# Attention gathers: POOL waits at every twelfth of 832 transfers until its latest one has landed

## The chip, the core and the metric

The kernel runs on one core of a Trainium2 chip. The core has five engines with a queue of their own each: TensorE (PE, matrix products), VectorE (DVE), ScalarE (ACT), GpSimd (POOL) and SyncE (SP). They meet only through semaphores. Transfers between the device's memory (HBM) and the core's own are issued from SP's, ACT's or POOL's queue and done by 16 DMA engines. The metric is the time of one execution on the device in microseconds; lower is better.

## What is computed

A graph layer stack on x [6250, 256] with 106,250 edges, sorted by destination: two hypergraph convolutions, an LSTM over the nodes, an attention over the edges (here), and a mixture of experts. The change touches the attention alone, which the reference writes, for each of 8 heads, as

```python
h = x @ W_h
s_dst = h @ a_h[:d]
s_src = h @ a_h[d:]
logits = jax.nn.leaky_relu(s_dst[e0] + s_src[e1], NEG_SLOPE)
m = jax.ops.segment_max(logits, e0, num_segments=n)
ex = jnp.exp(logits - m[e0])
denom = jax.ops.segment_sum(ex, e0, num_segments=n) + EPS
alpha = ex / denom[e0]
return jax.ops.segment_sum(alpha[:, None] * h[e1], e0, num_segments=n)
```

and then `x = x + _L1_gnn_ref(_layernorm(x, axis=-1), edge_index, L1_gnn_W, L1_gnn_a)`. The rows h[e1] of an edge's other end lie anywhere in the table and have to be gathered.

## The kernel before

The kernel is a list of stages, one after the other. Each stage is a block in which every engine has its own program; all engines meet at its end, and then the next stage begins. Four **row passes** (`stage_row_pass`, named s1 to s4) come first, then the LSTM's sweeps, a stage over the nodes that writes the table `h_t` (256 values and 8 scores for each node, 264 columns), then the attention (`stage_attention`), then the routing and the experts.

**Tiles and rounds.** The edges are padded to 106,496 and cut into NT = 832 tiles of 128. A tile's rows are fetched by one indirect transfer: POOL issues it with 128 row numbers from `ids`, and 128 rows of 264 float32 numbers land in one slot of `at_rows`. Sixteen tiles (TIT) make a round, of which there are 52 (NIT); eight tiles (JT) make a group, 104 in all. `at_rows` has room for RB = 4 rounds, that is AHEAD = 64 tiles, and tile t uses slot t % 64. There are four semaphores `rows_in`, one for each round's slots; every transfer adds 16 to the one of its slot when it has landed.

**POOL** has nothing in this stage but the 832 gathers, written out one after the other (line 1995). Ahead of every fourth it waits for `summed`, which PE raises when the tiles are summed that used these slots 64 tiles before. There is no other wait.

**ACT** opens a round's preparation in `prepare`: it waits until all 16 transfers of the round have landed and copies their scores to `at_zc` (line 2007). PE turns that (line 2337, `at_ps_z`), DVE adds the scores of the destinations, and a chain of scans, transposes and copies over DVE, PE and ACT takes the running maxima and the exponentials. It ends with ACT writing the weights into the round's slots (line 2022). The steps of the preparation of round n + 1 and round n + 2 are written between the 16 tiles of round n, in all three queues.

**DVE** multiplies four tiles at a time by their weights (line 2210), makes the one-hot matrices of the destinations (line 2217), and finishes each group. **PE** multiplies one-hot by rows (line 2400) and adds the tiles of a group in `at_part`. **SP** loads what the preparation needs of the edges' own scores (`at_own`, `at_cut`), and stores and loads 128 rows of x for each group. The stage opens with work that its rounds do not have: DVE fills in the maxima of the destinations, and SP moves them out and in again.

**The row passes** gather too, from tables of 256 columns, with line 557. There, `paced` gathers have a wait like this one at every twelfth (BURST = 12):

```python
                    if paced(j) and (before + 1) % BURST == 0:
                        pool.wait_ge(rows_in[before // JT % R], 16 * JT * (before // JT // R) + 16 * (before % JT + 1))
```

Of the kernel before, what the change touches and what calls it, by code (L numbers as in the profile page):

```python
# [28 lines left out]
TIT = 16  # L29
# [34 lines left out]
BURST = 12  # L64
# [1753 lines left out]
def stage_attention(nc, cst, io, table, x2, to, acc):  # L1818
# [9 lines left out]
    AHEAD = RB * TIT  # L1828
# [3 lines left out]
    with ExitStack() as ctx:  # L1832
# [44 lines left out]
        rows_in = [m.sem(f"at_rows_in{i}") for i in range(RB)]  # L1877
# [111 lines left out]
        @block.gpsimd  # L1989
        def _(pool):  # L1990
            for t in range(NT):
                if t % G4 == 0:
                    pool.wait_ge(summed, t + G4)
                    pool.sem_inc(issue, 1)
                pool.indirect_dma_start(rows[:, t % AHEAD, :], None, table,  # L1995
                                        bass.IndirectOffsetOnAxis(cst["ids"][:, t:t + 1], 0)
                                        ).then_inc(rows_in[t % AHEAD // TIT], 16)
# [1110 lines left out]
```

## Time and profile before

| | us |
|---|---|
| median of 3 runs | 5805.88 |
| lowest and highest | 5800.66 and 5807.05 |
| the profiled execution | 5810.5 |
| its span, first to last instruction | 5808.8 |
| attention, first gather to the next stage's first load | 4172.7 to 5287.5 |

The trace is of one execution. Each engine's row tells how long its instructions took, and for the idle time before an instruction what ended it: another engine's instruction, a transfer that landed ("DMA"), or "issue", where the engine waited for nothing that the trace shows. A gather's duration on POOL is the time in which POOL writes its descriptors; the rows themselves arrive later, and the time to landing is counted from the start of the issue. The granted TensorE clock is a share of full speed.

### The profile page before, as it was taken

The page shows a single profiled execution, that of the slowest core. Times are in us where ns is not written, and L with a number is a line of the kernel's source. Part 1 is how long each engine was busy: PE and PEld are TensorE (multiplying, and loading weights), DVE is VectorE, ACT ScalarE, POOL GpSimd, SP SyncE. Part 2 cuts the span into 40 slices and gives each one's busy share as a digit, 9 for nine tenths or more (in the row PEclk, how much of TensorE's full clock was granted, in tenths as well). Part 3 has the DMA queues.
Part 4 walks back from the last instruction along what each step waited for, and adds up shares of the span by engine and source line. Part 5 has one row for each costly group of instructions (what it writes and reads, how often), then busy time and mean ns, then how long its engine had stood idle before and what let it go on. Part 6 is the DMA issues. An engine that isn't in the chain of part 4 may idle for free. (4 is left out here: it accounts for less than half of the span.)

```text
span 5808.8 us, 71099 instructions
## 1 busy us (share of the span) xinstructions
PE 4226.6 (73%) x19994; PEld 3444.5 (59%) x19994; DVE 2699.3 (46%) x6935; ACT 1516.8 (26%) x3308; POOL 3368.6 (58%) x3423
## 2 busy tenths in 40 slices
PE   2614667758999588876888689996456666666598
PEld 2413446647778476665666589994344444444487
DVE  7713443333333212115555422226577777776444
ACT  1002222223333233222333344333311111112243
POOL 5777776656666566656666401112577777772555
PEclk8767778879999799898999899998778877776699
DMA  7912224455555455546767503600655555554355
GB/s 269 297 41 61 72 73 141 136 170 157 166 171 171 150 171 172 163 141 208 212 203 213 177 33 102 174 0 23 175 160 141 143 141 142 141 143 131 96 93 88
DMA packets 524369, 822.33 MB, mean 142 GB/s; under 512 B 92586, under 2 KB 428835, under 8 KB 520523
## 3 DMA queue, kind: packets, MB, share of 16 engines
q0 software_dynamic: 158784, 367.62, 24.3%
q1 hardware_dynamic: 269235, 331.42, 18.2%
q10 hardware_dynamic: 96056, 120.04, 6.4%
q8 instruction: 103, 1.69, 0.1%
q14 instruction: 191, 1.56, 0.1%
HBM read 658.73 MB, written 198.82 MB: 148 GB/s over the span
## 5 line engine op out<-in xcount | busy, mean ns | idle before, releaser
L557 POOL DMA_INDIRECT acc<-table,ids x1296 | 1266.2, 977 | 704.6 <-issue 372.9
L1102 PE MATMUL s_part<-acc 128*128 128x257 f32 x3456 | 977.0, 436 | 507.5 <-DMA acc<-table,ids 313.7
L1120 PE MATMUL s_part<-both_halves,s_ring 128*128 128x512 f32 x3598 | 915.3, 408 | 318.4 <-ACT s_ring L660 318.4
L1102 PEld LDWEIGHTS s_part<-acc 128*128 128x128 f32 x3456 | 738.5, 221 | 672.4 <-DMA acc<-table,ids 342.7
L1120 PEld LDWEIGHTS s_part<-both_halves,s_ring 128*128 128x128 f32 x3598 | 695.9, 196 | 477.1 <-issue 309.4
L1995 POOL DMA_INDIRECT at_rows<-h_t,ids x832 | 815.5, 980 | 260.9 <-issue 247.8
L660 ACT ACTIVATE s_ring<-acc 128x896 fp32r<-128x896 bf16 x514 | 455.4, 939 | 524.7 <-DMA acc<-counted 260.3
L2400 PE MATMUL at_part<-at_rows,at_onehot 128*128 128x264 f32 x1664 | 571.6, 470 | 4.0 <-DVE at_onehot L2217 4.0
L695 ACT ACTIVATE acc<-s_part 128x257 f32<-128x257 f32 (+1 forms) x312 | 138.9, 446 | 1579.8 <-PE s_part L1085 870.2
L557 POOL DMA_INDIRECT acc<-xn_d,ids x432 | 435.5, 1008 | 181.3 <-issue 127.7
L574 POOL DMA_INDIRECT counted<-acc,s_place x416 | 425.5, 1023 | 126.8 <-issue 126.5
L1593 POOL COPY acc<-h 128x125 f32 x160 | 66.5, 427 | 588.0 <-DVE h L1621 588.0
L767 DVE TENSOR_TENSOR acc<-acc 128x256 f32<-128x256 f32 x96 | 41.0, 427 | 763.0 <-ACT acc L695 649.2
L2400 PEld LDWEIGHTS at_part<-at_rows,at_onehot 128*128 128x128 f32 x1664 | 350.0, 231 | 65.5 <-issue 11.8
L832 DVE TENSOR_TENSOR acc<-s_fixed,rel 128x1024 f32<-128x1024 f32 x216 | 263.8, 1222 | 150.5 <-ACT acc L695 145.7
L1120 PE MATMUL s_part<-both_halves,acc_counts 128*128 128x512 f32 x1106 | 282.4, 397 | 1.2 <-ACT acc_counts L660 1.2
L916 DVE TENSOR_TENSOR acc<-acc 128x896 f32<-128x896 bf16 (+1 forms) x144 | 158.7, 1102 | 267.0 <-DMA acc<-counted 249.0
L779 DVE TENSOR_SCALAR s_inv<-acc 128x1 f32<-128x1 f32 x216 | 33.0, 153 | 534.3 <-ACT acc L695 532.3
L2826 POOL DMA_INDIRECT out<-ex_y,ex_ids x112 | 180.3, 1609 | 163.0 <-DMA out<-ex_y,ex_ids 105.1
L2210 DVE TENSOR_TENSOR at_rows<-at_rows,at_ps_w 128x1024 f32<-128x1024 f32 x208 | 250.6, 1205 | 39.9 <-issue 39.3
L1120 PEld LDWEIGHTS s_part<-both_halves,acc_counts 128*128 128x128 f32 x1106 | 205.7, 188 | 45.2 <-ACT acc_counts L660 1.6
L1538 PE MATMUL sw_ps<-xs,wih 128*128 x1600 | 189.3, 277 | 1.2 <-PEq L1494 1.2
(424 smaller groups left out, 6578.8 us busy)
## 6 DMA issues: line engine op xcount, KB each, us to landing
acc<-counted SPq DMA_DIRECT2D x672, 224.0 KB, 3.7
xs_d<-blank SPq DMA_DIRECT2D x38, 1032.0 KB, 14.1
counted<-in_x ACTq DMA_DIRECT2D x24, 1568.0 KB, 11.1
table<-acc ACTq DMA_DIRECT2D x214, 128.0 KB, 2.6
acc<-table,ids POOLq DMA_INDIRECT x1299, 3.0
both_halves<-table SPq DMA_DIRECT2D x21, 896.0 KB, 12.1
ex_x<-xs_d SPq DMA_DIRECT2D x60, 258.0 KB, 3.3
at_rows<-h_t,ids POOLq DMA_INDIRECT x832, 2.9
```

The costliest lines, as they stand in the source:

```text
L557: pool.indirect_dma_start(rows[:, j % R, k, 0:D], None, table[0:NP_, :], bass.IndirectOffsetOnAxis(cst["ids"][:, t:t + 1], 0)).then_inc(ro ...
L574: pool.indirect_dma_start(cst["counted_flat"], bass.IndirectOffsetOnAxis(place[:, q, k:k + 1], 0), times_out[:, q, k:k + 1], None, bounds_ ...
L660: act.activation(chunk(n).bitcast(F32R), staged[:, n % CR, :], ACT.Copy).then_inc(widened, 1)
L832: dve.tensor_tensor(onehot[:, j % OG], iota.unsqueeze(1).to_broadcast([P, JT, P]), cst["rel"][:, 1, JT * g:JT * g + JT].unsqueeze(2).to_br ...
L916: dve.tensor_tensor(sums, before, staged[:, n % CR, :], ALU.add).then_inc(a_summed, 2 if c == 1 else 1)
L1102: ins = pe.matmul(part[i % 4][:, 0:D + 1], onehot[:, k % OG, t, :], rows[:, k % R, t, 0:D + 1], start=False, stop=(t == JT - 1))
L1120: ins = pe.matmul(part[i % 4][:], chunk(n)[:, b * P:(b + 1) * P].bitcast(F32R), both[:, c * BG + b].bitcast(F32R), start=(c == 0 and b == ...
L1538: pe.matmul(ps[u][half][:, q * C:(q + 1) * C], wih[:, kk, col:col + P], xs[:, kk, bass.ds(step, 1), :].rearrange("p a c -> p (a c)"), star ...
L1995: pool.indirect_dma_start(rows[:, t % AHEAD, :], None, table, bass.IndirectOffsetOnAxis(cst["ids"][:, t:t + 1], 0)).then_inc(rows_in[t % A ...
L2210: dve.tensor_tensor(rv[:, :, 0:D].rearrange("p t (h d) -> p t h d", h=H8), rv[:, :, 0:D].rearrange("p t (h d) -> p t h d", h=H8), ps_w[:, ...
L2400: ins = pe.matmul(part[k][:, 0:W], onehot[:, t, :], row, start=(t % JT == 0), stop=False)
L2826: pool.indirect_dma_start(out, bass.IndirectOffsetOnAxis(ids[u][:, c:c + 1], 0), y[u][:, c, :], None, compute_op=ALU.add).then_inc(added[u ...
```

## The change

One wait is added to POOL's program of the attention. Ahead of gathers t = 12, 24, 36 and so on, POOL waits until the semaphore of the slot of gather t - 1 has the value that it gets when that gather and all others before it on this semaphore have landed. The other engines' programs are the same, and so is the order of POOL's gathers. The number 12 is that of the row passes.

```diff
@@ -1992,6 +1992,8 @@
                 if t % G4 == 0:
                     pool.wait_ge(summed, t + G4)
                     pool.sem_inc(issue, 1)
+                if t and t % BURST == 0:
+                    pool.wait_ge(rows_in[(t - 1) % AHEAD // TIT], 16 * TIT * ((t - 1) // AHEAD) + 16 * ((t - 1) % TIT + 1))
                 pool.indirect_dma_start(rows[:, t % AHEAD, :], None, table,
                                         bass.IndirectOffsetOnAxis(cst["ids"][:, t:t + 1], 0)
                                         ).then_inc(rows_in[t % AHEAD // TIT], 16)
```

## Rows read from the trace of the kernel before

**Rows 1.** The page: span, and busy time of each engine.

```profile
span 5808.8 us, 71099 instructions
PE 4226.6 (73%) x19994; PEld 3444.5 (59%) x19994; DVE 2699.3 (46%) x6935; ACT 1516.8 (26%) x3308; POOL 3368.6 (58%) x3423
```

**Rows 2.** The source line of the gathers: duration min/median/max, idle before, landing.

```profile
L1995 POOL DMA_INDIRECT at_rows<-h_t,ids x832: 950/957/1986, 4172.7 to 5240.3; - x167
...
  issue: 247.8, 813
  PEq L2324: 7.7, 1
  PE at_part L2400: 5.5, 18
...
DMA to landing us min/median/max: 2.7/2.9/5.1
L1995 POOL DMA_INDIRECT at_rows<-h_t,ids x832 | 815.5, 980 | 260.9 <-issue 247.8 <-PEq L2324 7.7 <-PE at_part L2400 5.5
```

**Rows 3.** Groups of POOL, 4300 to 5200 us: busy, mean ns | idle before.

```profile
L1995 POOL DMA_INDIRECT at_rows<-h_t,ids x704 | 687.0, 976 | 214.4 <-issue 209.9 <-PE at_part L2400 4.6
```

**Rows 4.** POOL in order of time: start, duration, what, idle before and releaser.

```profile
4699.98 0.96 POOL L1995 DMA_INDIRECT at_rows<-h_t,ids  x1 [0.31 <-issue]
4701.24 0.96 POOL L1995 DMA_INDIRECT at_rows<-h_t,ids  x1 [0.30 <-issue]
```

**Rows 5.** Busy time of each engine in stretches: columns in the first row.

```profile
core 0: us, PE busy (x) PEld busy (x) DVE busy (x) ACT busy (x) POOL busy (x), PEclk, DMA share, GB/s
1800.00:2350.00 550.00, 441.70 (x1818) 361.35 (x1817) 126.15 (x292) 163.41 (x239) 338.79 (x347) 0.89 0.54 165
2800.00:3300.00 500.00, 409.72 (x1749) 335.01 (x1748) 277.92 (x768) 161.80 (x309) 306.63 (x317) 0.91 0.69 206
4172.00:4253.00 81.00, 8.85 (x30) 5.08 (x31) 59.15 (x113) 3.73 (x12) 62.35 (x60) 0.50 0.80 211
4300.00:5200.00 900.00, 624.73 (x2322) 432.12 (x2320) 688.22 (x1919) 103.80 (x402) 685.87 (x704) 0.80 0.53 142
```

**Rows 6.** Waits of ACT, 4300 to 5200 us: total, times, longest.

```profile
ACT at_zc L2007 <- DMA at_rows<-h_t,ids: 135.5, 40, 4.7
ACT at_rows L2022 <- PE at_ps_w L2366: 106.4, 44, 4.1
```

**Rows 7.** In order of time, the last gather and its round's first instruction.

```profile
5240.30 1.17 POOL L1995 DMA_INDIRECT at_rows<-h_t,ids  x1 [0.30 <-issue]
5245.19 0.31 ACT L2007 ACTIVATE at_zc<-at_rows 128x128 f32<-128x128 f32 x1 [5.70 <-DMA at_rows<-h_t,ids]
```

**Rows 8.** In order of time, the next stage's first load and POOL's next work.

```profile
5287.46 0.42 SPq L2482 DMA_DIRECT2D rw<-in_rw  x1
...
5328.48 1.01 POOL L2501 DMA_INDIRECT xs_d<-ro_f,ro_pos  x1 [87.02 <-DVE ro_pos L2709]
```

**Rows 9.** POOL in order of time in a row pass, around a wait.

```profile
2314.93 0.95 POOL L557 DMA_INDIRECT acc<-table,ids  x1 [0.30 <-issue]
2316.19 0.95 POOL L557 DMA_INDIRECT acc<-table,ids  x1 [0.30 <-issue]
2319.20 0.95 POOL L557 DMA_INDIRECT acc<-table,ids  x1 [2.06 <-DMA acc<-table,ids]
2320.45 0.95 POOL L557 DMA_INDIRECT acc<-table,ids  x1 [0.30 <-issue]
```

**Rows 10.** The source line of the row passes' gathers, the same columns.

```profile
L557 POOL DMA_INDIRECT acc<-table,ids x1296: 945/949/2742, 1252.7 to 3288.3; - x186
...
  DMA acc<-table,ids: 316.6, 98
  DMA acc<-xn_d,ids: 48.1, 18
...
DMA to landing us min/median/max: 2.7/3.0/13.0
```

**Rows 11.** Waits of POOL, first 1800 to 2350 us, then 2800 to 3300 us.

```profile
POOL acc L557 <- DMA acc<-table,ids: 68.9, 25, 4.6
...
POOL acc L557 <- DMA acc<-table,ids: 89.8, 25, 6.1
```

**Rows 12.** DMA issues, 4172 to 4252 us: times, and median us to landing.

```profile
at_rows<-h_t,ids POOLq DMA_INDIRECT x59, 3.4
```

**Rows 13.** In order of time: the first round's last gather and its first instruction.

```profile
4195.20 0.99 POOL L1995 DMA_INDIRECT at_rows<-h_t,ids  x1 [0.30 <-issue]
...
4202.37 0.31 ACT L2007 ACTIVATE at_zc<-at_rows 128x128 f32<-128x128 f32 x1 [40.44 <-DMA at_rows<-h_t,ids]
```

**Rows 14.** In order of time: gathers t = 63 and 64.

```profile
4257.28 0.95 POOL L1995 DMA_INDIRECT at_rows<-h_t,ids  x1 [0.31 <-issue]
4258.66 1.05 POOL L1995 DMA_INDIRECT at_rows<-h_t,ids  x1 [0.43 <-issue]
```

## The prediction

> **What bounds the kernel now.** I read first the page's busy times and the two execution times [rows 1], to have the scale: 5808.8 us of span, 5810.5 us for that execution, 5805.88 us for the median of the three runs. The page alone says nothing of one stage, so the second view is the source line of the changed instruction [rows 2]. It has 832 gathers on POOL, from 4172.7 to 5240.3 us, 18% of the span. POOL's idle time ahead of them is 247.8 us in 813 pieces of 0.30 us, of which no other engine is the cause, and 5.5 us that fall to PE. The 87.02 us before POOL's next work after the last gather belong to the next stage.
>
> The third view is the list of groups for the steady stretch 4300 to 5200 us [rows 3]: 704 gathers of 976 ns with 214.4 us of idle time between them. 687.0 + 214.4 = 901.4 us, the whole stretch. So one gather starts every 1.28 us (1.26 us where no gather is long [rows 4]), whatever the others do. The fourth is the table of engines for the same stretch [rows 5]: DVE 688.22 of 900 us, PE 624.73, the 16 DMA engines 0.53 of their time. The fifth is what ACT waits for [rows 6]: 40 times, for 135.5 us in all, at_zc waits for a gather to land. That instruction opens the preparation of a round of 16 tiles, and PE's transposes stand behind it in PE's one queue. I read these together: **POOL's rate of issue sets the pace**, the consumers are ready some 3.4 us early in most rounds, and the landing latency itself is hidden, because POOL never asks for it.
>
> At the end of the stage the last gather starts at 5240.30 us, its round's at_zc starts at 5245.19 [rows 7], and the next stage's first loads are issued at 5287.46 us [rows 8]. The stages follow each other with a barrier, so what the last gather loses arrives at the end of the kernel in full.
>
> **The change, part by part.** Nothing is removed or moved. A wait is added ahead of gather t = 12, 24, ... 828, that is 828 / 12 = 69 waits. The semaphore's target is 16 for each gather of that slot of the ring up to t - 1, all of them, so it is met only when gather t - 1 has landed, and all before it in its slot. The quickest landing in this stage takes 2.7 us from its issue [rows 2] and the next gather would start after 1.28, so the wait is never met in advance. What stands behind it on POOL are only the further gathers. Who waits for these is ACT's at_zc, and behind it PE and DVE. SP and ACT get no instruction, and their own DMAs hang on the consumers' progress, thus come later by the same amount.
>
> The price of one wait is the idle time before the waiting gather less the 0.30 us that stand there now. The same kind of wait stands in the row passes (line 557, also at every twelfth gather), and there it can be read. In [rows 9] the twelfth gather of a burst starts at 2316.19, the next at 2319.20 us with 2.06 us of idle time. The quickest landing of that line is also 2.7 us [rows 10]; 0.95 + 2.06 = 3.01, so from landing to the next start some 0.3 us pass. The eleven gathers behind it are 1.25 us apart, as before it: nothing is caught up.
>
> For the typical wait in attention I take its own landing, median 2.9 us [rows 2]: 2.9 + 0.3 - 0.96 = 2.24 us idle. But a mean lies over a median. In the stretch 1800 to 2350 us of the row passes, with a DMA share of 0.54 as here 0.53 [rows 5], the median landing of 3.0 would give 3.0 + 0.3 - 0.95 = 2.35 us, and 25 waits took 68.9 us, 2.76 each [rows 11], which is 0.4 more. The slowest landing there is 13.0 us and here 5.1 [rows 2, 10], so I take under half of that skew: **2.4 us of idle time, 2.1 us more than now**. The bounds are 2.06 from below (1.76 more) and 2.76 from above (2.46 more).
>
> Five of the 69 waits (t = 12 to 60) fall into the stage's opening, where the DMA engines are 0.80 busy [rows 5] and the median landing is 3.4 us [rows 12]. The last gather of the first round started at 4195.20 and the ACT instruction that waits for it at 4202.37 us [rows 13], 7.2 us later. I put the first wait at 7.2 - 1.28 = 5.9 us and the other four at 3.4 + 0.3 - 1.28 = 2.4 us each: 15.5 us. Nothing covers them: the fourth round's last gather, t = 63, starts at 4257.28 and the next follows after 0.43 us [rows 14], so POOL came to the end of the ring of 64 just when the first tiles were summed, and did not stand still.
>
> The sum: 64 x 2.1 + 15.5 = 134.4 + 15.5 = **150 us**. The consumers hide nothing of it, since they are the ones that wait. Ends: 64 x 1.76 + 5 x 1.76 = 121 us if all waits are like the shortest, and 64 x 2.46 + 5 x 5.9 = 187 us if the steady ones are like the row passes' and the opening's like its first. One small gain is possible: gathers here last 980 ns in the mean over a shortest of 950 [rows 2], and if the pauses took all of it away, 832 x 0.03 = 25 us would come back. In the row passes, where such waits stand, the median is 949 but single ones still reach 2742 ns [rows 10], so I count nothing for it and let it pull the lower end of the range down.
>
> The row says that a landing takes 2.7 to 5.1 us. The Trainium skill's page "DMA: Bandwidth & Descriptors", section "Anatomy of one DMA", gives 2.0 us plus the bytes over 436,000 per us, for a transfer issued by GpSimd. For 128 x 264 numbers of 4 bytes that is an estimate of 2.3 us, with which the sum would be 69 x (2.3 + 0.3 - 1.28) = 91 us; the trace shows no landing so short here, and I go by the trace. The same page, section "Latency and other measured facts", says that a lighter load on HBM makes the fixed part smaller. If the pauses did that, landings would go towards the shortest row, 2.7 us, and the sum towards 121 us, which is inside the range.
>
> **The rivals.** First, **the ring of 64 tiles hides a part**. If POOL ran ahead of the consumers, its lead of 64 x 1.28 = 82 us would absorb as much once: 150 - 82 = 68 us, 5874 us. For it: the ring is four rounds deep and consumers' own busy time is at most 76% (688.22 of 900). Against it: in 40 rounds of the 44 in the steady stretch the consumers wait for the newest gather [rows 6], so the lead is used up there.
>
> Second, **waits as dear as in the passes together**: 316.6 + 48.1 us in 98 + 18 waits are 3.14 us each [rows 10], 2.84 more than now; 69 x 2.84 = 196 us, 6002 us. For it: with fewer gathers in flight SP's transfers may share the DMA engines in another rhythm. Against it: from 2800 to 3300 us, with the DMA engines 0.69 busy, 25 waits took 89.8 us, 3.59 each, and at 0.54 they took 2.76 [rows 5, 11]; attention is at 0.53 outside its opening.
>
> Third, the other side: **the pause empties the transfers' queue and the next burst is issued faster**. It needs that the 1.28 us between gathers is itself backlog. Then each of 763 unwaited gathers would have to start 150 / 763 = 0.20 us sooner to cancel the waits, at a spacing of 1.08 us; at 1.03 us the kernel would come to 5806 + 150 - 763 x 0.25 = 5765 us. For it: in the opening single gathers last up to 1986 ns. Against it: after a wait in the row passes the spacing is 1.25 us from the first gather on [rows 9], and the median here is 957 ns over a shortest of 950.
>
> Fourth, **the change does nothing**, 5806 us: that would need a target already met when POOL comes to it, against 2.7 us for the quickest landing.
>
> **How the numbers follow.** The forecast is 5805.9 + 150 = 5956 us, with a chance of 0.85. The dearer waits have 0.07, the hiding ring 0.04, the faster bursts 0.02, no effect 0.02. The range goes from 5922 (121 us, less 5 for shorter gathers) to 5992 us (187 us), which holds the forecast's bounds and leaves the others out. About 0.2%, 12 us, is what can be told from no change. Slower by more than that: 0.85 + 0.07 + 0.04 = 0.96; within it 0.02; faster 0.02.
>
> **What would show it.** Right: at the changed line, a releaser "DMA at_rows<-h_t,ids" 69 times with some 2.4 us each, the other gathers still 0.30 us apart and 950 to 980 ns long, the last gather some 150 us later, about 46 us from its end to the next stage's loads as now, and a longer wait of ACT's at_zc. The first step is wrong if POOL shows PE as the releaser for long, the second if the landing's median leaves 2.9 us, the third rival if unwaited gathers come closer than 1.25 us. The prediction is wrong as a whole if the stage's length grows by less than 121 us or more than 187.

## The result, and the profile after

| | before | after |
|---|---|---|
| median of 8 runs, us | 5803.11 | 5963.97 |
| lowest and highest | 5794.43 and 5807.05 | 5949.26 and 5971.73 |
| profiled execution | 5810.5 | 5966.16 |

The ratio is 1.0273, with a 95% interval of 1.0261 to 1.0285: the kernel is slower by 161 us, where 150 were forecast and the range ended at 5992 us.

Of the page, the span and the busy times of the engines, as in [rows 1]:

```profile
span 5964.5 us, 71099 instructions
PE 4241.1 (71%) x19994; PEld 3458.9 (58%) x19994; DVE 2695.9 (45%) x6935; ACT 1516.0 (25%) x3308; POOL 3358.7 (56%) x3423
```

Instruction counts are the same, and the busy times nearly so. The 156 us by which this execution is longer than the one before are time in which the engines stand idle. Where it lies, the source line of the gathers tells (it has moved from 1995 to 1997), with the same columns as [rows 2]: duration min/median/max, first and last start, then the idle time ahead of them by what ended it, and who waited for them:

```profile
L1997 POOL DMA_INDIRECT at_rows<-h_t,ids x832: 947/953/1984, 4175.5 to 5399.4; - x167
its engine sat idle before it (us, times) until:
  issue: 230.4, 756
  DMA at_rows<-h_t,ids: 177.0, 67
  PEq L2326: 7.5, 1
  PE at_part L2402: 6.1, 8
who waited for it (us, times):
  ACT at_zc L2009: 374.5, 51
```

From the first to the last gather it took 1067.6 us before, now 1223.9, which is 156.3 more. The new releaser is the landing of a gather, 67 times and 2.64 us each. Two more of the 69 waits are put down to PE: there POOL waited for both at once, and PE's signal came in the same moment (its longest is 2.2 us in the list of waits below; before it was 0.3). And ACT, the consumer, waits 374.5 us for landings in place of 189.2: it was ready before the rows landed, and now it is ready by a wider margin.

In order of time around one steady wait, as in [rows 4 and 9] (start, duration, what, idle before):

```profile
4710.12 0.95 POOL L1997 DMA_INDIRECT at_rows<-h_t,ids  x1 [0.30 <-issue]
4711.38 1.13 POOL L1997 DMA_INDIRECT at_rows<-h_t,ids  x1 [0.30 <-issue]
4714.61 0.95 POOL L1997 DMA_INDIRECT at_rows<-h_t,ids  x1 [2.10 <-DMA at_rows<-h_t,ids]
4715.87 0.95 POOL L1997 DMA_INDIRECT at_rows<-h_t,ids  x1 [0.30 <-issue]
```

The gather behind the wait and those that follow come at the old spacing. Nothing is caught up. The engines' busy times for the steady stretch, with the columns of [rows 5], and POOL's waits from 4320 us to its last gather (total, times, longest):

```profile
4320.00:5360.00 1040.00, 640.60 (x2317) 446.12 (x2316) 690.37 (x1918) 104.40 (x404) 692.76 (x715) 0.74 0.46 125
```

```profile
POOL at_rows L1997 <- issue: 205.7, 675, 0.3
POOL at_rows L1997 <- DMA at_rows<-h_t,ids: 148.7, 60, 3.6
POOL at_rows L1997 <- PE at_part L2402: 6.1, 8, 2.2
```

The 60 waits in it took 2.48 us each. The DMA engines are busy 0.46 of the time in place of 0.53, and PE's mean granted clock is 0.74 in place of 0.80. Neither is needed to explain the time: the account below finds all of it in POOL's waits. The stage's opening is different. These are its waits ahead of t = 12, 24 and 36 in the list in order of time:

```profile
4202.91 1.32 POOL L1997 DMA_INDIRECT at_rows<-h_t,ids  x1 [9.62 <-DMA at_rows<-h_t,ids]
...
4221.36 1.33 POOL L1997 DMA_INDIRECT at_rows<-h_t,ids  x1 [2.19 <-DMA at_rows<-h_t,ids]
...
4243.51 0.95 POOL L1997 DMA_INDIRECT at_rows<-h_t,ids  x1 [6.81 <-DMA at_rows<-h_t,ids]
```

The first and the third are dear. Ahead of the first SP had issued a store of 832 KB to `cut_lines`, at 4187.21 us. Ahead of the third lie these of SP's issues, the stores and loads of the edges' own scores:

```profile
4214.59 9.18 SPq L1929 DMA_DIRECT2D own_edges<-acc_att  x8
4225.92 0.34 SPq L1941 DMA_DIRECT2D at_own<-own_edges  x1
4226.30 0.64 SPq L1943 DMA_DIRECT2D at_cut<-cut_lines  x1
4227.06 0.51 SPq L1941 DMA_DIRECT2D at_own<-own_edges  x1
4227.61 0.57 SPq L1943 DMA_DIRECT2D at_cut<-cut_lines  x1
4228.22 8.13 SPq L1929 DMA_DIRECT2D own_edges<-acc_att  x6
```

That these transfers make the two waits dear is seen from their place only; no run moved them.

The account of the profiled pair, from the idle times of all 69 waits in the list in order of time: the 64 steady waits average 2.46 us, 64 x (2.46 - 0.30) = 138 us; the five of the opening sum to 23.8 us, less 5 x 0.30 makes 22 us; the gathers themselves became 975 ns long in place of 980, which gives 4 us back (815.5 us in [rows 2], 811.5 here). 138 + 22 - 4 = 156 us. The medians are 161 us apart; the 5 us between lie inside the spread of the runs.

```profile
L1997 POOL DMA_INDIRECT at_rows<-h_t,ids x832 | 811.5, 975 | 421.0 <-issue 230.4 <-DMA at_rows<-h_t,ids 177.0 <-PEq L2326 7.5
```

### The profile page after: what moved, and what is told of

Same layout as the page of the kernel before. It is cut to its first block and busy times, and to the rows that moved or that the text cites. A ratio compares the mean times of both kernels' runs of the same rounds, so it can differ in the third digit from the quotient of the medians.

```text
span 5964.5 us, 71099 instructions
## 1 busy us (share of the span) xinstructions
PE 4241.1 (71%) x19994; PEld 3458.9 (58%) x19994; DVE 2695.9 (45%) x6935; ACT 1516.0 (25%) x3308; POOL 3358.7 (56%) x3423
## 5 line engine op out<-in xcount | busy, mean ns | idle before, releaser
L1997 POOL DMA_INDIRECT at_rows<-h_t,ids x832 | 811.5, 975 | 421.0 <-issue 230.4
L2402 PE MATMUL at_part<-at_rows,at_onehot 128*128 128x264 f32 x1664 | 584.9, 479 | 4.0 <-DVE at_onehot L2219 4.0
L2339 PE MATMUL at_ps_z<-ident,at_zc 128*128 128x128 f32 x52 | 24.5, 471 | 281.8 <-ACT at_zc L2009 281.8
```

The lines of the kernel that those rows point to most:

```text
L2402: ins = pe.matmul(part[k][:, 0:W], onehot[:, t, :], row, start=(t % JT == 0), stop=False)
```

## The experiments

The theory to be tested: each wait costs the part of the landing latency that no other gather covers, the consumers hide none of it, and the sum is the number of waits times that. The rivals: the ring of 64 tiles hides a fixed part; the wait instruction, or the limit on what is in flight, costs the time, not the latency; short bursts are issued faster. Times are set against runs of the kernel before on the same chip, whose medians were 5802.64, 5800.81 and 5802.27 us for the three batches (e1 to e4, e5 to e8, e9 and e10).

**More and fewer waits (e1, e6).** One number changes, 12 to 4 and to 24:

```diff
-                if t and t % BURST == 0:
+                if t and t % 4 == 0:
```

> The wait stands at every fourth gather in place of every twelfth: 207 waits in place of 69. Theory (each wait adds its own idle time less 0.30 us, and all of it reaches the end): with the 2.63 us that the 69 waits took in the mean, 207 x 2.33 = 482 us, if the waits are as dear; with the shortest wait seen, 2.02 us, 207 x 1.72 = 356 us. So 6159 to 6285 us. Rival (a fixed lead of the ring hides part of the total, once): a cost that grows less or more than in proportion, since what is hidden once is hidden in both: 3 x 161 + 2 x 82 = 647 us, 6450 us. Rival (short bursts leave an empty queue and are issued faster): the gathers' spacing falls under 1.25 us.

> The wait at every 24th gather, 34 waits, at t % 16 = 8 and 0 in turn. Theory: 32 steady waits at (2.12 + 2.83) / 2 - 0.30 = 2.18 us are 70 us, and two in the opening 2 to 10 us: 5875 to 5883 us. Rival (the cost goes by what is in flight at the wait, so that longer bursts make dearer waits): over 5890 us.

Measured: 6202.87 us, ratio 1.0701 (1.0673 to 1.0728), for the 207 waits, and 5871.02 us, ratio 1.0110 (1.0087 to 1.0134), for the 34. The cost is 400 us, 161 us and 70 us for 207, 69 and 34 waits, or 1.93, 2.33 and 2.06 us for one. It is not quite one price, and it does not follow the number of waits: the opening and SP's transfers (below) meet a different share of them in each kernel. The first time is inside the range expected; the second is 4 us under it. In that kernel the 16 steady waits at t % 16 = 0 took 2.18 us and the 16 at 8 took 2.10, where 2.83 and 2.12 were expected: the changed kernel's price for a place in the round did not carry over, and SP's loads of `at_own` and `at_cut` lay close (as measured below) to none of the 32. POOL's releasers in the kernel with 207, whole, then its landings:

```profile
L1997 POOL DMA_INDIRECT at_rows<-h_t,ids x832: 947/953/1712, 4164.8 to 5632.4; - x167
...
  DMA at_rows<-h_t,ids: 470.7, 207
...
DMA to landing us min/median/max: 2.7/2.8/12.0
```

470.7 - 207 x 0.30 = 409 us, and the gathers themselves took 807.7 us in place of 815.5, which gives 8 back: 401 us, against 400 measured. The durations keep the changed kernel's median of 953 ns, and the idle time between gathers without a wait is 190.2 us for 624, 0.30 each. Short bursts are not issued faster, beyond these 8 us, and the third rival is out. With a fixed lead of 82 us hidden, the 34 waits would have cost next to nothing; they cost 70 us, so the first rival is out too. The median landing fell from 2.9 to 2.8 us with the pauses, while the DMA engines were busy 0.38 of the time (4320 to 5600 us) in place of 0.53. For that the Trainium skill's "DMA: Bandwidth & Descriptors", section "Latency and other measured facts", has its rule that a lighter load on HBM makes the fixed part smaller. The trace agrees in direction, by 0.1 us, too little to pay for anything.

**The same wait, three gathers later (e3, e4).** Both wait once for each round until its 16 gathers have landed, e3 right behind the last of them (its condition is `if t and t % TIT == 0`, with the wait of the change), e4 three gathers further on:

```diff
-                if t and t % BURST == 0:
-                    pool.wait_ge(rows_in[(t - 1) % AHEAD // TIT], 16 * TIT * ((t - 1) // AHEAD) + 16 * ((t - 1) % TIT + 1))
+                if t > TIT and t % TIT == 3:
+                    pool.wait_ge(rows_in[(t - TIT) % AHEAD // TIT], 16 * TIT * ((t - TIT) // AHEAD + 1))
```

> The same with the wait ahead of the first gather of each round (t % 16 = 0), 51 waits, for the whole round before. Theory of place: 51 x (2.83 - 0.30) = 129 us, 5932 us, some 35 us over the kernel with the wait at 8. Rival (place means nothing): equal to the kernel with the wait at 8, within 5 us.

> POOL waits for the same event as in the kernel with the wait at 0 (all 16 gathers of the round before have landed), once for each round, but three gathers later, ahead of t % 16 = 3, 51 waits. Theory (only the part of the landing latency that no gather covers is paid): the round's last gather was issued 4 x 1.27 = 5.1 us before, a landing takes 2.9 us and 0.3 us to the next start, so nearly every wait is met: 5803 to 5815 us. Rival (the pause as such, an emptied queue or the instruction itself, costs the time): 51 x 1.8 = 92 us or more, about 5895 us.

Measured: 5935.54 us, ratio 1.0234 (1.0208 to 1.0261), and 5806.52 us, ratio 1.0013 (1.0000 to 1.0026). POOL's releasers in the second:

```profile
  issue: 250.8, 823
  PEq L2326: 7.6, 1
  DMA at_rows<-h_t,ids: 3.0, 2
  PE at_part L2402: 1.8, 6
```

51 waits for the same event, and 2 of them are seen, 3.0 us together. So neither the instruction nor this limit on what is in flight costs anything that can be told from the noise (0.26%, 15 us, at most, where e3 lost 133). What costs is that POOL stands still while the newest gather is on its way. POOL hardly pauses in e4, so this run does not try a pause by itself. That a pause costs nothing beyond its own length is read from the changed kernel: the idle times at its waits make up the whole loss, and the gathers behind them come at the old spacing.

**The place in the round (e2, e3, e9).** The steady waits of the changed kernel took 2.12, 2.26, 2.64 and 2.83 us (16 of each) at t % 16 = 8, 4, 12 and 0. One wait for each round at 8, one at 0:

```diff
-                if t and t % BURST == 0:
+                if t % TIT == 8:
```

> One wait for each round of 16 gathers, always ahead of its ninth (t % 16 = 8), 52 waits. Theory of place (in the changed kernel the waits at t % 16 = 8 took 2.12 us and those at 0 took 2.83 us, because SP issues its loads and stores around the round's end and these delay the landing): 52 x (2.12 - 0.30) = 95 us, and one dear wait in the opening, 5900 to 5908 us. Rival (the place means nothing, all waits cost the mean): 52 x (2.46 - 0.30) = 112 us and the opening, 5917 to 5925 us.

Measured: 5891.46 us, ratio 1.0162 (1.0135 to 1.0190), 44 us under the kernel with the waits at 0. That is 9 us under the range given for the place (5900 to 5908) and further from the one for the rival. The theory had the steady waits right (2.10 us for 2.12); but the opening's waits cost more than it thought (11.98 us ahead of t = 8, 5.03 ahead of t = 40), and the gathers themselves took 803.5 us in place of 815.5, a gain of 12 us that it did not have. Of the 44 us, the 48 steady waits are 39. POOL's waits, 4240 us to the stage's end, first with the wait at 8, then at 0:

```profile
POOL at_rows L1997 <- DMA at_rows<-h_t,ids: 90.2, 43, 2.2
POOL at_rows L1997 <- PE at_part L2402: 14.1, 11, 2.2
```

```profile
POOL at_rows L1997 <- DMA at_rows<-h_t,ids: 139.1, 48, 3.4
```

At 8 the 48 steady ones take 2.10 us each and never more than 2.2 (six are put down to PE, whose signal POOL waits for at the same place); at 0 they take 2.90. In order of time, a wait at 0 with SP's issues ahead of it:

```profile
4723.44 0.36 SPq L1962 DMA_DIRECT2D out<-at_x  x1
4723.98 0.33 SPq L1964 DMA_DIRECT2D at_x_row<-x_d  x1
4724.65 0.33 SPq L1941 DMA_DIRECT2D at_own<-own_edges  x1
4725.17 0.59 SPq L1943 DMA_DIRECT2D at_cut<-cut_lines  x1
4727.95 0.95 POOL L1997 DMA_INDIRECT at_rows<-h_t,ids  x1 [3.01 <-DMA at_rows<-h_t,ids]
```

Of the 47 waits from t = 80 on in that kernel, 36 have such a group of four close to their last gather (from 1.5 us before its issue to 2.7 us behind it) and took 3.16 us in the mean; 10 have none and took 2.11, and one has a single load. To see whether it is the loads' doing, e9 moves two of the four behind the round's landing, and leaves the wait where it is:

```diff
                 if left == 3:
+                    held = (n + 2) % RB
+                    sp.wait_ge(rows_in[held], 4 * TIT * (n + 2 - held) + 16 * TIT)
                     load(n + 3, (u + 1) % 2)
...
-            tiles_in_groups(sp, program)
+            for n in range(NIT):
+                program(n, n % RB, min(3, NIT - 1 - n))
```

> As the kernel with the wait at t % 16 = 0, but SP's loads of at_own and at_cut (193 KB a round), which it issued just ahead of many of these waits, are issued after the 16 gathers of the round have landed; SP's loop over the rounds is written out for it. Theory (these loads are what makes the landing late: in that kernel 36 steady waits with them close by took 3.16 us and 10 without took 2.11): the steady waits come to 2.1 to 2.4 us, 51 x 0.6 = 31 us less, 5900 to 5912 us. Rival (the round's last gather is late for another reason): the waits stay at 2.9 us and the time at 5935 us.

Measured: 5915.16 us, ratio 1.0198 (1.0180 to 1.0217), 20 us under e3 and 3 us over the range expected. POOL's waits from 4250 us on:

```profile
POOL at_rows L2000 <- DMA at_rows<-h_t,ids: 117.7, 49, 2.8
```

2.40 us each in place of 2.90. The same count gives 36 with SP's issues close by; they have now only `out` and `at_x_row` there, and took 2.51 us; the 10 without took 2.10. SP's loop is also written out in e9, which was not run alone; the waits with nothing close by did not change. So 0.65 us of the dear waits was the loads of `at_own` and `at_cut`, and 0.4 us goes with the other two. The gain was 20 us, not the 31 expected: the expectation took all of the excess as the moved loads'. That `out` and `at_x_row` cause the last 0.4 us is not shown: it was seen beside them, and they were not moved.

**The opening alone (e5).**

```diff
-                if t and t % BURST == 0:
+                if t and t % BURST == 0 and t < AHEAD:
```

> Only the five waits ahead of gathers 12 to 60 stand, the 64 later ones are left away. Theory: they cost what the changed kernel's trace shows at them, 23.8 us of idle time less 5 x 0.30 = 22 us: 5825 us; the prediction had put them at 15.5 us. Rival (the ring's lead hides what is lost in the opening, since the consumers have not begun): 5803 to 5808 us.

Measured: 5816.97 us, ratio 1.0027 (1.0016 to 1.0039), 16 us. POOL's releasers:

```profile
  DMA at_rows<-h_t,ids: 21.4, 5
```

Five waits, 4.3 us each, 21.4 - 1.5 = 20 us of added idle time and 16 of added time, 8 us less than the 5825 expected and 9 us over the rival's upper end. From first to last gather it took 18.6 us more than before. Here the ring would have had its best chance: the consumers had not begun when these gathers went out. Nearly all of the time is lost all the same, because POOL is the limit for the 768 gathers that follow, and a start that is late stays late.

**The same wait in the row passes (e7, e8, e10).** The row passes have had this wait all along, at 2.84 us over the normal 0.30 [rows 10], with the same picture of consumers that wait for the landing. e7 is the kernel before without them:

```diff
-                    if paced(j) and (before + 1) % BURST == 0:
-                        pool.wait_ge(rows_in[before // JT % R], 16 * JT * (before // JT // R) + 16 * (before % JT + 1))
```

e8 keeps a bound on what is in flight, but waits late, as e4 does:

```diff
-                    if paced(j) and (before + 1) % BURST == 0:
-                        pool.wait_ge(rows_in[before // JT % R], 16 * JT * (before // JT // R) + 16 * (before % JT + 1))
+                    if paced(j) and j % 2 == 0 and k == 3:
+                        pool.wait_ge(rows_in[(j - 1) % R], 16 * JT * ((j - 1) // R + 1))
```

> The attention as before the change, and in the four row passes the wait at every twelfth gather is taken away (116 of them showed, 365 us of idle time of POOL, 3.14 us each). Theory as for the attention (a wait costs its idle time less 0.30 us where the consumers wait for the gathers): up to 116 x 2.84 = 329 us faster, 5474 us, less what the passes' other limits give back (PE stood 507 us for gathers that had not landed). Rival (the passes' SP and ACT transfers share the DMA engines with the gathers and fall behind when POOL never pauses): equal or slower, 5800 us and more.

> As before the change, but in the row passes POOL waits at every 16th gather for a group that ended three gathers earlier, in place of every twelfth for the latest. What is in flight stays bounded, the latency is mostly covered. Theory: most of what the unpaced kernel gains, without its risk: 5500 to 5700 us. Rival (SP's transfers need POOL's full pauses): 5800 us and more.

Measured: 5562.54 us, ratio 0.9577 (0.9554 to 0.9600), and 5558.04 us, ratio 0.9584 (0.9560 to 0.9607). Both beat the kernel before by 4.2%, some 240 us, and cannot be told from each other. POOL's releasers in e7 (the line is 555 there), against 316.6 + 48.1 us for landings and 11.9 + 8.8 us for PE before:

```profile
L555 POOL DMA_INDIRECT acc<-table,ids x1296: 946/949/2747, 1203.1 to 3039.3; - x186
...
  issue: 516.3, 1677
  PE s_part L1083: 115.2, 40
  PE s_part L1118: 3.4, 11
```

The 364.7 us ahead of 116 gathers are gone. 98 us came back (118.6 in place of 20.7) as a wait that had been hidden: PE has not yet freed the slots of the group three before, which the gather needs. And 16 us came back as the normal 0.30 us of 79 more gathers (516.3 us in place of 500.6). 364.7 - 98 - 16 = 251 us less idle time of POOL; from its first to its last gather the passes took 249 us less, the profiled execution 244, and the median of the runs is 238 us lower. In e8, with the late wait:

```profile
  PE s_part L1085: 104.4, 41
  DMA acc<-table,ids: 6.2, 8
```

The rival, that SP's and ACT's transfers fall behind without POOL's pauses, is not borne out: from 1180 to 3050 us the DMA engines are 0.65 busy, at 198 GB/s, where they were 0.59 busy, at 180 GB/s, from 1230 to 3300 us before, and the passes are shorter. That e7, with no such wait at all, is as fast as e8 also means that no need for a bound was found here.

```profile
1180.00:3050.00 1870.00, 1618.60 (x7050) 1337.59 (x7049) 718.87 (x1817) 643.57 (x1066) 1274.28 (x1299) 0.94 0.65 198
```

e10 has the change and the unpaced passes together.

> The change, and the row passes without their waits. Theory (the stages follow each other with a barrier, so the two effects add): 5562.5 + 161 = 5723 us, within 10 us. Rival (one hides a part of the other): outside it.

Measured: 5721.76 us, ratio 0.9857 (0.9834 to 0.9881), 159 us over e7, where the change alone gave 161: the effects add.

## Why the prediction was right, point by point

- **POOL's rate sets the pace.** Right. ACT waited 51 times for landings (44 before). POOL's idle time ahead of the gathers grew from 260.9 to 421.0 us, 160 us; less the 4 us of shorter gathers that is the 156.3 us by which the stage grew, with nothing hidden. The six kernels with waits for the newest gather in the attention alone agree with that account within 7 us (idle time at the waits, less 0.30 us for each and what the gathers' own length gave back, against the measured time), and so does the one with the late wait.
- **69 waits, none met in advance.** Right: 67 under the landing's name and 2 under PE's.
- **The steady wait, 2.4 us of idle time.** It was 2.46, and 64 of them cost 138 us in place of 134. The reason given for the part above the median landing was only "a mean lies over a median", borrowed from the row passes at under half. The runs showed what it is. In the changed kernel 31 of the 64 have nothing of SP's close by and took 2.13 us, near the lower bound of 2.06; 16 beside `out` and `at_x_row` took 2.64, 14 beside SP's four issues took 2.92, and the other three 2.79. So the size was near partly by luck: a discount from the row passes stood for transfers of SP's that the prediction did not look at.
- **The opening, 15.5 us.** This is the term that was mis-sized most, by 7 us: it was 22 us in the profiled execution, 16 to 20 when alone. The first wait took 9.6 us, not 5.9 + 0.3, and the wait at t = 36 took 6.8 us, not 2.7. The row used for the first was of the landing of t = 15, issued six microseconds later than t = 11; and the four others were priced by a median, though SP's 16 stores of `own_edges` stand in the trace at a known place.
- **Shorter gathers.** Counted at nothing, with 25 us as the bound. 4 us came back here, 8 in e1 and 12 in e2; why it differs, no run shows.
- **The end.** From the last gather's end to the next stage's first load 43.8 us (5400.4 to 5444.1), 46 before.
- **The sum by the Trainium skill's price of a transfer.** The estimate of 91 us from "DMA: Bandwidth & Descriptors", section "Anatomy of one DMA", is below the 161 measured: no landing of these gathers took under 2.7 us, and the trace's 2.9 us was the number to take.
- **The rivals.** The ring hides nothing that could be told (e5, e6), the 0.30 us between gathers stays in short bursts (e1), and the wait does what it says. The dearer waits of the row passes were not reached: 2.63 us here over all 69, 3.14 there.

## What to carry to other kernels

Where a queue's rate of issue is the limit, a wait for the newest transfer of that queue costs landing latency plus restart less one spacing, each time. Here that was 1.8 us for one with nothing else close by (2.10 - 0.30) and 2.3 in the mean. Consumers with room to spare did not hide it, though the ring had 64 slots: they were waiting for the same gathers. A bound on what is in flight is free if it asks for a transfer that is old enough: here the same event, asked for three gathers later, cost nothing that could be told. And a wait of this kind that already stands in a tuned kernel is worth the same look: taking it from the row passes, or asking late, was worth 4.2%.

## What was not expected of the hardware

A gather's landing depends on what another queue issues around it more than on the length of the burst before it. With one wait for each round at its start (e3, e9) the idle time was 2.10 us with nothing of SP's close by, 2.51 with a store and a load of 128 KB beside it, and 3.16 with two more loads of 64 and 129 KB. Only the step from 3.16 to 2.51 was tested by moving transfers. The burst's length hardly shows: with bursts of 4, 12 and 24, the waits with nothing of SP's close by took 2.10, 2.13 and 2.11 us. That does not say what more gathers in flight would do. At one gather every 1.26 us and 2.9 us to the landing only some three are under way at a time, an estimate from the rows, in all of these bursts alike. And in the stage's opening one wait for the newest of only four gathers took 11.11 us, while those ahead of t = 12, 16 and 20 took 2.05 to 2.14 us:

```profile
4168.60 1.14 POOL L1997 DMA_INDIRECT at_rows<-h_t,ids  x1 [0.30 <-issue]
4180.85 1.24 POOL L1997 DMA_INDIRECT at_rows<-h_t,ids  x1 [11.11 <-DMA at_rows<-h_t,ids]
```

That is the kernel with 207 waits, ahead of t = 4. POOL issued four gathers and stood for 11 us, with SP's four loads of `runs` (832 KB each) issued just ahead of them. That these loads are the cause was not tested.
